# Four edits at the edges of a fused norm, latent-attention and gated-FFN kernel on eight cores

## The chip, the cores and the metric

The kernel runs on the 8 cores of one Trainium2 chip, one launch for all of them. The metric is device time in microseconds of the slowest core. Cores do not talk to each other: each takes one batch element and half of its query rows (every second block of 128 tokens), and reads all keys of that batch element.

## The reference, cut to what matters

```python
xn = layernorm(x)                                   # x: 4 x 2048 x 4096, no scale or shift
c_q = xn @ w_q_down                                 # 1536
q_nope, q_rope = c_q @ w_q_up_nope, rope(c_q @ w_q_up_rope)     # 32 heads x 128, 32 x 64
c_kv, k_rope = xn @ w_kv_down, rope(xn @ w_k_rope)  # 512, and 64 shared by all heads
scores = (q_nope @ wuk_h) @ c_kv.T + q_rope @ k_rope.T          # / sqrt(192), causal softmax
out_h = (probs @ c_kv) @ wuv_h.T                    # 32 heads x 128
s = concat(out_h) @ w_out                           # 4096 x 4096
g = silu(xn @ (qweight * scale + zero).T + bias)    # 4096 x 4096, one scale and zero per 128 inputs
y = x + s * g
```

## The kernel before, in words

Each engine has its own program, written out by hand; semaphores tie them. Data goes through four stages.

**Prologue** (0 to about 210 us). The 2048 rows of x arrive as 16 blocks t of 128 rows, each in two halves of 1 MB (`load_half`, on SP's queue, six buffers `xa`). VectorE (DVE) takes the statistics (L471), ScalarE (ACT) normalises into `xnb` (L420), TensorE (PE) transposes with an identity in four pieces q of 8 tiles (`turn_rows`, L543, three PSUM buffers `ps_x`), DVE and ACT copy the pieces to `xnT_own`. `latent(t, q)` multiplies a piece with a quarter of the key weights `wkv_bf` (four loads of 1152 KB by POOL's queue, which casts float32 to bfloat16) into `ps_ka` and `ps_kb` (L557, L559). The next step rotates and transposes the result (`latent_row`, `rotary_row`, `transpose_latent`). In the loop over t, PE does `turn_rows(t, q)` and then `latent(t - 1, q)`. DVE works in order: in step t it copies piece q of block t, and between these copies it takes the statistics of block t + 2:

```python
if t < 16 and q < 3:
    ve.wait_ge(a_xtr, n + 1)
    ve.tensor_copy(xnT_of(t)[:, 8 * q:8 * q + 8, :], ...)
if t + 2 < 16:
    statistics(t + 2, 2 * q)
    statistics(t + 2, 2 * q + 1)
```

The own 1024 normalised rows, turned, are stored to a DRAM scratch `xn_scr` (8 MB) for the last stage.

**Query down-projection** (to about 384 us): 768 matmuls of 512 columns, L595.

**Attention** (to about 1303 us), 32 heads h with 8 slots p, s = 8h + p. Per slot PE computes scores (L711, L712), DVE masks and takes the maximum (`maxima`), ACT exponentiates into P (`exponentials`), SP transposes P into PT by DMA (L986), and PE multiplies with v four slots later (`values`, L725). Projections of the next head fill PE between them (`project_k`, `project_q`, `project_v`, `project_r`), all through two PSUM banks that count up in groups (`groups_before`, `own_groups_done`, `rotary_group` name the group numbers). `project_r(j, hf)` makes the rotary queries of a pair of heads for half the rows; DVE rotates them (`rotate`) and SP transposes them (`turn_queries`). The first pair's second half is made in slot 1 of head 0 and is needed in slot 4.

**Last stage** (16 column blocks oc of 256). PE does 256 matmuls of the attention output with `wo_r` (four pieces kc of 64; L788 for the very first piece, L1060) and 256 of the normalised rows `xnT` with `wg_r` (L1081). `wo_r` is loaded and cast by POOL's queue. The quantised weights arrive in `q_st` (1 MB), DVE dequantises them to `w_nat` (L1144), and SP transposes them by DMA to `wg_r` (L971): `turn_weights(b)` waits for the dequantised piece, issues the load of q_st for piece b + 2, waits for a free `wg_r` and issues two transposes. After each half of a block PE waits for its own last matmul and then signals the fourth buffer free:

```python
pe.wait_ge(sp_mm, 4 * (oc + 1))
pe.nop().then_inc(wo_used, 1)
```

The first loads of the last stage (a quarter of `xnT`, two of q_st, the scales `scz` and the bias `bias_bc`) stand in SP's queue in slot 250 of 256, between transposes of P; the other quarters of xnT are in SP's queue among the first weight transposes. Their places in SBUF belong to attention until then, so each has a wait.

## Time and profile before

| | |
|---|---|
| median of three runs | 2240.67 us (2239.55 to 2241.15) |
| profiled execution, its own time | 2243.96 us |
| span of its slowest core (5), first to last instruction | 2242.4 us |
| spans of the eight cores | 2231.2 to 2242.4 us |
| PE busy (slowest core) | 2102.5 us, 94% of the span |
| DVE / ACT / POOL busy | 1094.6 / 691.8 / 82.2 us |
| moved by DMA, slowest core | 358.06 MB, mean 160 GB/s |

How to read it: the profile is of one execution, on the slowest core. A row of the view of waits says which engine and line waited for which, how long in total, how often, and the longest. A row of the timeline says start, length, engine, line, operation, the count of merged instructions, and in brackets the idle time before it with what ended it. SPq is the issuing of a DMA by SP. A row of windows says, for a stretch, busy time and count of each engine, the granted TensorE clock, the busy share of the DMA engines and their GB/s.

### The profile page before, as it was taken

What the parts mean: (1) busy time and instruction counts of PE and PEld (TensorE: products, weight loads), DVE (VectorE), ACT (ScalarE), POOL (GpSimd) and SP (SyncE); (2) the same over time, 40 slices, a digit from 0 to 9 for tenths busy, and PEclk for the clock granted to TensorE, in tenths of its full rate; (3) what the DMA queues carried; (4) which work ended last, traced back from release to release, by engine and by line L of the source; (5) the groups of instructions that cost most, each with busy time, mean ns of one, the idle gap of its engine ahead of it and who ended that gap; (6) DMA issues with size and microseconds to landing.
All of it is one profiled execution on the core that took longest, in us unless ns stands there. A gap on an engine that the chain in (4) does not pass through costs nothing.

```text
span 2242.4 us, 48934 instructions; the slowest of 8 cores (2231.2 to 2242.4 us)
## 1 busy us (share of the span) xinstructions
PE 2102.5 (94%) x19040; PEld 1596.6 (71%) x19040; DVE 1094.6 (49%) x2288; ACT 691.8 (31%) x1099; POOL 82.2 (4%) x134
## 2 busy tenths in 40 slices
PE   0999999899999999999999577999999999999998
PEld 0887444566666666666666366888888888888887
DVE  2884000466666666666666434444444444444442
ACT  1564001455555555555555300000000000000000
POOL 0000000000000000000000000000000000000000
PEclk9999999999999999999999789999999999999999
DMA  9867542699999988988987999999999999999992
GB/s 205 274 222 195 108 77 40 82 136 138 138 137 134 139 134 136 137 131 133 138 129 119 189 196 232 193 186 186 189 191 192 183 184 187 186 191 191 192 188 53
DMA packets 613281, 358.06 MB, mean 160 GB/s; under 512 B 497088, under 2 KB 567104, under 8 KB 606272
## 3 DMA queue, kind: packets, MB, share of 16 engines
q1 hardware_dynamic: 535232, 243.25, 58.3%
q0 software_dynamic: 43008, 78.13, 24.9%
q10 hardware_dynamic: 34816, 33.56, 5.1%
q8 instruction: 157, 2.57, 0.5%
q14 instruction: 68, 0.56, 0.1%
HBM read 286.17 MB, written 25.17 MB: 139 GB/s over the span
## 4 chain that ended last, share of the span: by engine, by line
PE 90%; SPq 4%; DMA 3%; issue 1%; DVE 1%; ACT 0%; POOL 0%; DVEq 0%; ACTq 0%; POOLq 0%
PE ps_all L1081 19%; PE ps_all L1060 19%; PE ps_all L595 7%; PE ps_all L649 7%; PE ps_all L711 6%; PE ps_all L725 6%; PE ps_all L712 5%; PE ps_all L669 5%; PE ps_all L658 5%; PE ps_all L681 4%; PE ps_ka L557 3%; PE ps_kb L559 3%; SPq L971 2%; PE ps_x L543 1%; DMA xa<-x_ln 1%
## 5 line engine op out<-in xcount | busy, mean ns | idle before, releaser
L1081 PE MATMUL ps_all<-wg_r,xnT 128*128 128x256 bf16 x4096 | 454.3, 274 | 27.4 <-DMA wg_r<-w_nat 11.0
L1081 PEld LDWEIGHTS ps_all<-wg_r,xnT 128*128 128x128 bf16 x4096 | 401.6, 98 | 80.1 <-issue 31.9
L1060 PE MATMUL ps_all<-wo_r,oT 128*128 128x256 bf16 x4032 | 442.7, 273 | 7.3 <-PE ps_all L1081 7.3
L1144 DVE TENSOR_SCALAR w_nat<-q_st,scz 128x128 bf16<-128x128 int32 x1024 | 267.6, 346 | 368.1 <-DMA wg_r<-w_nat 368.1
L1060 PEld LDWEIGHTS ps_all<-wo_r,oT 128*128 128x128 bf16 x4032 | 393.5, 98 | 56.4 <-issue 11.1
L907 ACT ACTIVATE P<-ps_all,negm 128x2048 bf16<-128x2048 f32 (+7 forms) x256 | 312.8, 1223 | 250.6 <-DVE negm L838 250.6
L838 DVE TENSOR_REDUCE negm<-ps_all 128x1 f32<-128x2048 f32 (+7 forms) x256 | 347.7, 1358 | 82.7 <-PE ps_all L712 65.9
L711 PE MATMUL ps_all<-kn,qn 128*128 128x512 bf16 (+1 forms) x640 | 230.4, 360 | 18.6 <-DMA qr<-qr_row 7.9
L712 PE MATMUL ps_all<-krT,qr 128*128 128x512 bf16 (+1 forms) x640 | 225.6, 360 | 0.0
L835 DVE TENSOR_TENSOR ps_all<-ps_all,mask_sb 128x256 f32<-128x256 f32 x256 | 110.2, 431 | 188.9 <-PE ps_all L712 185.7
L725 PE MATMUL ps_all<-v,PT 128*128 128x128 bf16 x2304 | 173.1, 221 | 23.2 <-DMA PT<-P 23.2
L725 PEld LDWEIGHTS ps_all<-v,PT 128*128 128x128 bf16 x2304 | 149.6, 99 | 62.8 <-issue 25.6
L1121 ACT ACTIVATE gb_t<-gb_t 128x512 f32<-128x512 f32 x64 | 40.3, 630 | 485.0 <-DVE gb_t L1155 459.1
L649 PE MATMUL ps_all<-c_qT,wh 128*128 128x512 bf16 x768 | 176.5, 380 | 0.0
L595 PE MATMUL ps_all<-xnT_own,wqd_bf 128*128 128x512 bf16 x768 | 166.1, 379 | 1.6 <-ACT c_qT L462 1.6
L1117 ACT CAST s_keep<-ps_all 128x512 bf16<-128x512 f32 x64 | 37.3, 585 | 354.6 <-PE ps_all L1060 354.6
L595 PEld LDWEIGHTS ps_all<-xnT_own,wqd_bf 128*128 128x128 bf16 x768 | 75.0, 98 | 91.9 <-issue 1.7
L669 PEld LDWEIGHTS ps_all<-wh,c_kvT 128*128 128x128 bf16 x2048 | 123.6, 98 | 22.6 <-issue 0.2
L669 PE MATMUL ps_all<-wh,c_kvT 128*128 128x128 bf16 x2048 | 135.1, 219 | 0.0
L658 PE MATMUL ps_all<-c_kvT,wh 128*128 128x512 bf16 x512 | 131.1, 379 | 1.4 <-ACT qn L887 1.4
L557 PE MATMUL ps_ka<-wkv_bf,xnT_own 128*128 128x288 bf16 x512 | 129.6, 289 | 0.0
L559 PE MATMUL ps_kb<-wkv_bf,xnT_own 128*128 128x288 bf16 x512 | 129.6, 289 | 0.0
(64 smaller groups left out, 1487.8 us busy)
## 6 DMA issues: line engine op xcount, KB each, us to landing
q_st<-q_t SPq DMA_DIRECT2D x64, 1024.0 KB, 10.2
xa<-x_ln SPq DMA_DIRECT2D x32, 1024.0 KB, 7.4
wo_r<-wout_t POOLq DMA_DIRECT2D x64, 512.0 KB, 11.7
wh<-wh_t POOLq DMA_DIRECT2D x32, 640.0 KB, 9.1
x_t<-x_ln ACTq DMA_DIRECT2D x64, 256.0 KB, 4.5
out_own<-x_t ACTq DMA_DIRECT2D x64, 256.0 KB, 3.6
wqd_bf<-wqd_t POOLq DMA_DIRECT2D x12, 1024.0 KB, 8.7
xnT<-xn_scr SPq DMA_DIRECT2D x4, 2048.0 KB, 21.7
```

The costliest lines, as they stand in the source:

```text
L595: mm = pe.matmul(bank(5 + n % 2), wqd_bf[(m + 2) % 4][:, K * 128:K * 128 + 128], xnT_own[:, K * NT + t * 512:K * NT + t * 512 + 512], star ...
L649: mm = pe.matmul(out, wh[h % 2][:, K * 128:K * 128 + 128], c_qT[:, K * NT + t * 512:K * NT + t * 512 + 512], start=(K == 0), stop=(K == 11))
L658: mm = pe.matmul(out, wh[h % 2][:, 1536 + K * 128:1536 + K * 128 + 128], c_kvT[:, K * SEQ + t * 512:K * SEQ + t * 512 + 512], start=(K == ...
L669: mm = pe.matmul(out[:, u * 128:u * 128 + 128], c_kvT[:, K * SEQ + pos * 128:K * SEQ + pos * 128 + 128], wh[h % 2][:, 2048 + K * 128:2048 ...
L711: pe.matmul(out, q_n, kk, start=True, stop=False)
L712: pe.matmul(out, q_r, rr, start=False, stop=True).then_inc(s_mm, 1)
L725: mm = pe.matmul(bank(7)[:, (p % 4) * 128:(p % 4) * 128 + 128], PT[i][:, j * 128:j * 128 + 128], v[h % 2][:, pos[j] * 128:pos[j] * 128 + 128],
L838: ve.tensor_reduce(negm[h % 2][:, p:p + 1], ps_all[:, 512 * fb:512 * fb + 256 * (i + 1)], axis=AX.X, op=ALU.max, negate=True).then_inc(s_m ...
L907: ac.activation(P[i][:], ps_all[:, 512 * fb:512 * fb + 256 * (i + 1)], AF.Exp, bias=negm[h % 2][:, p:p + 1], accum_out=sums[h % 2][:, p:p ...
L1060: mm = pe.matmul(bank(rt // 2)[:, (rt % 2) * 256:(rt % 2) * 256 + 256], oT[:, K * NT + rt * 128:K * NT + rt * 128 + 128], wo_r[b % 4][:, k ...
L1081: mm = pe.matmul(bank(4 + rt // 2)[:, (rt % 2) * 256:(rt % 2) * 256 + 256], xnT[:, K * NT + rt * 128:K * NT + rt * 128 + 128], wg_r[b % 4] ...
L1144: op = ve.tensor_scalar(out=w_nat[b % 2][:, w:w + 128], in0=q_st[b % 2][:, w:w + 128], scalar1=scz[oc % 2][:, col:col + 1], scalar2=scz[oc ...
```

## The change

1. **Prologue.** SP issues four halves of x at once; halves 4 and 5 (and the key tables) wait for the first quarter of the key weights, halves 6 and on for the third. POOL issues quarters 0 and 1 when half 2 has landed, quarters 2 and 3 when half 4 has. PE does no `latent` in step 1; in step 2 it does `latent(0, q)` and `latent(1, q)` behind each `turn_rows(2, q)`. The rows of blocks 0 and 1 are rotated in step 3. The query tables and the mask are loaded after the last half of x.
2. **First rotary queries.** `project_r(0, 1)` moves from slot 1 of head 0 to just behind `project_r(0, 0)`, ahead of the first scores; the group numbers, `rotate(1)` and `turn_queries(1)` follow. POOL's third load of rotary weights is therefore let go by group 2 and not by group 10.
3. **Last stage's first loads.** q_st, scz and bias_bc for the first two pieces are issued by ACT in slot 249, the four quarters of xnT by ACT after the last exponential. xn_scr is laid out as 4096 rows of 1024 and not as 128 of 32768: 2 KB pieces both ways. POOL's third and later loads of wo_r wait for the last exponential. ACT waits at the start of attention until xn_scr is stored.
4. **No own waits on PE.** The 32 waits of PE for its own last matmul, with their NOPs, go; POOL and SP wait for `sp_mm` and `gp_mm` for the fourth buffer.

```diff
-    xn_scr = nc.dram_tensor("xn_scr", [128, 32 * NT], BF16, kind="Internal").ap()
+    xn_scr = nc.dram_tensor("xn_scr", [D, NT], BF16, kind="Internal").ap()
...
         def groups_before(h):
             if h == 0:
-                return 6
+                return 7
...
-            return groups_before(h) + (6 if h == 0 else 3)
+            return groups_before(h) + (5 if h == 0 else 3)
...
-            return (0, 9)[n] if n < 2 else own_groups_done(n - 2) + 2
+            return n if n < 2 else own_groups_done(n - 2) + 2
...
-            load_half(0)
-            load_half(1)
-
-            sp.wait_ge(xa_ld[0], 16)
-            sp.wait_ge(xa_ld[1], 16)
-            load_half(2)
-            load_half(3)
+
+            for u in range(4):
+                load_half(u)
+            sp.wait_ge(wkv_ld[0], 16)
+            load_half(4)
+            load_half(5)
             sp.dma_start(out=cosk[:], in_=cos_k[:]).then_inc(tab_ld, 16)
             sp.dma_start(out=sink[:], in_=sin_k[:]).then_inc(tab_ld, 16)
-            sp.wait_ge(wkv_ld[1], 16)
-            load_half(4)
-            load_half(5)
+            sp.wait_ge(wkv_ld[2], 16)
+            for u in range(6, 32):
+                sp.wait_ge(a_norm, u - 5)
+                load_half(u)
...
-            gp.wait_ge(xa_ld[0], 16)
-            gp.wait_ge(xa_ld[1], 16)
             for k in range(4):
+                if k == 0:
+                    gp.wait_ge(xa_ld[2], 16)
+                if k == 2:
+                    gp.wait_ge(xa_ld[4], 16)
...
-                    if t >= 1:
+
+                    if t == 2:
+                        latent(0, q)
+                    if t >= 2:
                         latent(t - 1, q)
...
             project_r(0, 0)
+            project_r(0, 1)
             project_q(0, 0)
...
                     if p == 1:
-                        if h == 0:
-                            project_r(0, 1)
                         project_q(h, 1)
...
+            def load_quarter(kc):
+                ac.dma_start(out=xnT[:, 8 * NT * kc:8 * NT * kc + 8 * NT].rearrange("p (k n) -> p k n", k=8),
+                             in_=xn_scr.rearrange("(k p) n -> p k n", p=128)[:, 8 * kc:8 * kc + 8, :]
+                             ).then_inc(xr_ld[kc], 16)
+
+            ac.wait_ge(xs_st, 16)
+            skip_rotary()
...
+                    if h == H - 1 and p == 1:
+
+                        for b in range(2):
+                            ac.dma_start(out=q_st[b][:].rearrange("p (t n) -> p t n", t=4),
+                                         in_=q_t[0, b].rearrange("t k p n -> p (t k) n")
+                                         ).then_inc(qs_ld[b], 16)
+                            ac.dma_start(out=scz[b][:], in_=scz_t[b]).then_inc(sz_ld[b], 16)
...
+            load_quarter(0)
+            ac.wait_ge(s_mm, 20 * H)
+            load_quarter(1)
+            ac.wait_ge(pv_mm, NSLOT)
+            load_quarter(2)
+            ac.wait_ge(o_ld[1], 16 * H)
+            load_quarter(3)
...
-                if s == NSLOT - 6:
-                    sp.wait_ge(pj_mm, own_groups_done(31))
-                    sp.wait_ge(xs_st, 16)
-                    load_rows(0)
...
             for b in range(64):
-                if b >= 4:
-                    gp.wait_ge(wo_used, b - 3)
+                if b >= 4 and b % 4 < 3:
+                    gp.wait_ge(wo_used, 3 * (b // 4 - 1) + b % 4 + 1)
+                elif b >= 4:
+                    gp.wait_ge(sp_mm, b - 3)
+                if b == 2:
+                    gp.wait_ge(s_exp, NSLOT)
...
-                pe.wait_ge(sp_mm, 4 * (oc + 1))
-                pe.nop().then_inc(wo_used, 1)
...
-                pe.wait_ge(gp_mm, 4 * (oc + 1))
-                pe.nop().then_inc(wg_used, 1)
```

The program of PE at its start, before and then in the changed kernel (x32 are the four pieces of one block's `turn_rows`; `xnb_77` and `xnb_78` are the two buffers of normalised rows, so the third row of the change is piece 0 of block 2):

```order
L543 MATMUL ps_x<-ident,xnb_77 128x128 x32
L543 MATMUL ps_x<-ident,xnb_78 128x128 x8
L557 MATMUL ps_ka<-wkv_bf,xnT_own 128x288
L559 MATMUL ps_kb<-wkv_bf,xnT_own 128x288
L557 MATMUL ps_ka<-wkv_bf,xnT_own 128x288
```

```order
L548 MATMUL ps_x<-ident,xnb_77 128x128 x32
L548 MATMUL ps_x<-ident,xnb_78 128x128 x32
L548 MATMUL ps_x<-ident,xnb_77 128x128 x8
L562 MATMUL ps_ka<-wkv_bf,xnT_own 128x288
L564 MATMUL ps_kb<-wkv_bf,xnT_own 128x288
```

All of block 1 and a first piece of block 2 now stand ahead of the first product with the key weights.

DVE's program at the same place, in the changed kernel, where its rows are the same as before but for line numbers (`xa_83` and `xa_84` hold halves 4 and 5, `xa_79` and `xa_80` then halves 6 and 7; the five COPY rows are pieces 0, 1, 2 of block 0 and pieces 0, 1 of block 1):

```order
L522 COPY xnT_own<-ps_x 128x8x128
L473 BN_STATS stats<-xa_83 128x6 x2
L522 COPY xnT_own<-ps_x 128x8x128
L473 BN_STATS stats<-xa_83 128x6 x2
L522 COPY xnT_own<-ps_x 128x8x128
L473 BN_STATS stats<-xa_84 128x6 x4
L478 BN_AGGR aggr_56<-stats 128x2
L480 RECIPROCAL rstd_60<-sd_58 128x1
L482 SCALAR_TENSOR_TENSOR nmr_62<-aggr_56,rstd_60 128x1
L522 COPY xnT_own<-ps_x 128x8x128
L473 BN_STATS stats<-xa_79 128x6 x2
L522 COPY xnT_own<-ps_x 128x8x128
```

Nothing moved here: the copy of piece 1 of block 1 stands behind statistics of half 6.

SP's program in the last slots of attention, before (PT_121 is slot 250, PT_116 is slot 251):

```order
L986 DMA_TRANSPOSE PT_121<-P_113 128x14x128
L976 DMA xnT<-xn_scr 128x8192
L1000 DMA q_st_127<-q_t 128x4x512
L1000 DMA q_st_128<-q_t 128x4x512
L1003 DMA scz_131<-scz_t 128x128
L1004 DMA bias_bc_133<-bias_t 128x256
L1003 DMA scz_132<-scz_t 128x128
L1004 DMA bias_bc_134<-bias_t 128x256
L986 DMA_TRANSPOSE PT_116<-P_108 128x4x128
```

and ACT's program in the changed kernel, from the exponential of slot 249 to that of slot 251:

```order
L913 ACTIVATE P_107,sums_53<-ps_all,negm_51 128x256
L893 ACTIVATE qn_96<-ps_all 128x512
L904 CAST v_100<-ps_all 128x512
L959 DMA q_st_127<-q_t 128x4x512
L962 DMA scz_131<-scz_t 128x128
L963 DMA bias_bc_133<-bias_t 128x256
L959 DMA q_st_128<-q_t 128x4x512
L962 DMA scz_132<-scz_t 128x128
L963 DMA bias_bc_134<-bias_t 128x256
L913 ACTIVATE P_113,sums_53<-ps_all,negm_51 128x1792
L913 ACTIVATE P_108,sums_53<-ps_all,negm_51 128x512
```

Seven loads have left SP's queue here; six of them stand in ACT's, ahead of the exponential of slot 250, and the seventh (a quarter of xnT) behind that of slot 255.

## Rows read from the trace of the kernel before

**Rows 1.** Waits of PE: total us, times, longest us.

```profile
PE ps_x L543 <- DVE xnT_own L517: 32.2, 2, 22.8
PE ps_all L725 <- DMA PT<-P: 23.2, 4, 12.0
PE ps_all L1081 <- DMA wg_r<-w_nat: 11.0, 1, 11.0
PE ps_all L1081 <- DMA xnT<-xn_scr: 8.7, 1, 8.7
PE ps_all L711 <- DMA qr<-qr_row: 7.9, 1, 7.9
PE ps_all L1081 <- PE ps_all L1060: 7.7, 16, 0.5
PE ps_all L1060 <- PE ps_all L1081: 7.3, 15, 0.6
```

**Rows 2.** Timeline of PE: one of the 32 half blocks of the last stage.

```profile
2149.51 28.11 PE L1081 MATMUL ps_all<-wg_r,xnT 128*128 128x256 bf16 x256 [0.48 <-PE ps_all L1060]
```

**Rows 3.** The page's costliest groups: the gated half (busy us, mean ns).

```profile
L1081 PE MATMUL ps_all<-wg_r,xnT 128*128 128x256 bf16 x4096 | 454.3, 274 | 27.4 <-DMA wg_r<-w_nat 11.0
```

**Rows 4.** Waits of all engines, and of SP's queue: two of the last stage.

```profile
POOL wo_r L1041 <- PE ps_all L1060: 697.4, 43, 59.6
...
SPq L964 <- DVE w_nat L1144: 127.0, 22, 14.8
```

**Rows 5.** Timeline of head 0: SP's second `turn_queries`, and PE's slot 4.

```profile
407.76 1.19 SPq L953 DMA_TRANSPOSE qr<-qr_row  x1
...
421.77 0.59 PE L711 MATMUL ps_all<-kn,qn 128*128 128x512 bf16 x1 [7.93 <-DMA qr<-qr_row]
```

**Rows 6.** Window behind that wait.

```profile
421.70:426.60 4.90, 4.83 (x24) 2.90 (x25) 2.19 (x2) 0.08 (x1) 0.00 (x0) 0.50 0.46 92
```

**Rows 7.** Timeline of the prologue's first 64 us.

```profile
12.71 2.28 POOL L399 DMA_DIRECT2D wkv_bf<-wkv_t  x4 [11.19 <-DMA xa<-x_ln]
...
37.50 1.13 SPq L363 DMA_DIRECT2D xa<-x_ln  x2
...
53.77 1.29 DVE L471 BATCH_NORM_STATS2 stats<-xa 128x6 f32<-128x512 f32 x2 [21.96 <-DMA xa<-x_ln]
...
55.79 1.01 PE L543 MATMUL ps_x<-ident,xnb 128*128 128x128 bf16 x8 [22.82 <-DVE xnT_own L517]
...
63.33 0.61 PE L543 MATMUL ps_x<-ident,xnb 128*128 128x128 bf16 x8
```

**Rows 8.** Windows of the prologue: key weights with tables, then x alone.

```profile
26.00:40.00 14.00, 1.01 (x8) 0.77 (x8) 3.80 (x8) 5.18 (x4) 0.00 (x0) 1.00 0.99 176
...
60.00:80.00 20.00, 20.00 (x194) 16.69 (x193) 17.84 (x40) 11.96 (x11) 0.00 (x0) 1.00 0.99 333
```

**Rows 9.** Timeline of SP's queue from slot 250; then ACT's exponential of slot 250.

```profile
1265.62 2.74 SPq L1000 DMA_DIRECT2D q_st<-q_t  x2
...
1275.96 4.25 SPq L986 DMA_TRANSPOSE PT<-P  x1
...
1305.10 17.22 SPq L971 DMA_TRANSPOSE wg_r<-w_nat  x2
...
1255.37 1.75 ACT L907 ACTIVATE P<-ps_all,negm 128x1792 bf16<-128x1792 f32 x1 [3.13 <-DVE negm L838]
```

**Rows 10.** Timeline of PE, from slot 254 into the last stage.

```profile
1272.46 1.65 PE L725 MATMUL ps_all<-v,PT 128*128 128x128 bf16 x14 [7.73 <-DMA PT<-P]
...
1292.78 3.62 PE L788 MATMUL ps_all<-wo_r,oT 128*128 128x256 bf16 x16
...
1340.63 9.20 PE L1081 MATMUL ps_all<-wg_r,xnT 128*128 128x256 bf16 x64 [8.68 <-DMA xnT<-xn_scr]
1360.86 16.31 PE L1081 MATMUL ps_all<-wg_r,xnT 128*128 128x256 bf16 x128 [11.03 <-DMA wg_r<-w_nat]
```

**Rows 11.** Windows: the passage from attention to the last stage, and a piece of it.

```profile
1254.00:1366.00 112.00, 64.00 (x513) 51.12 (x511) 32.42 (x97) 11.18 (x17) 4.01 (x6) 0.76 1.10 221
1302.00:1334.00 32.00, 29.47 (x269) 25.96 (x266) 4.68 (x17) 3.53 (x5) 2.97 (x4) 1.00 1.18 146
```

More of the change, by code:

```diff
@@ L383, in _ @@
             sp.dma_start(out=mask[:], in_=mask_d[:]).then_inc(att_ld, 16)
-            for u in range(6, 32):
-                sp.wait_ge(a_norm, u - 5)
-                load_half(u)
             sp.wait_ge(a_cp, 48)
             sp.wait_ge(a_cp3, 16)
-            sp.dma_start(out=xn_scr[:], in_=xnT_own[:]).then_inc(xs_st, 16)
+            sp.dma_start(out=xn_scr.rearrange("(k p) n -> p k n", p=128),
+                         in_=xnT_own[:].rearrange("p (k n) -> p k n", k=32)).then_inc(xs_st, 16)
         @blk.gpsimd
@@ L443, in _ @@
             for t in range(18):
+                if t == 3:
+                    latent_row(0)
+                    latent_row(1)
                 if t + 1 < 16:
@@ L450, in _ @@
                             ).then_inc(a_cp3, 1)
-                if t >= 2:
+                if t >= 4:
                     latent_row(t - 2)
@@ L511, in _ @@
                 for q in range(4):
-                    if q == 1 and t >= 2:
+                    if q == 0 and t == 3:
+                        rotary_row(0)
+                        rotary_row(1)
+                    if q == 1 and t >= 4:
                         rotary_row(t - 2)
@@ L741, in _ @@
                     if p == 0:
-                        copied_out(5 if h == 0 else groups_before(h) - 3)
+                        copied_out(6 if h == 0 else groups_before(h) - 3)
                         pe.wait_ge(qr_ld[0], 16 * (h // 2 + 1))
@@ L858, in _ @@
             rotate(0)
+            rotate(1)
             for h in range(H):
@@ L865, in _ @@
                         outputs(done // 4)
-                    if p == 1 and h == 0:
-                        rotate(1)
                     if p == 3 and h < 30:
@@ L932, in _ @@
                     if p == 1:
-                        if h == 0:
-                            skip_rotary()
                         keep_q(h, 1)
@@ L973, in turn_weights @@
                         in_=w_nat[b % 2][:, ot * 1024:ot * 1024 + 1024]).then_inc(wT_ld[b % 4], 16)
-            def load_rows(kc):
-                sp.dma_start(out=xnT[:, 8 * NT * kc:8 * NT * kc + 8 * NT],
-                             in_=xn_scr[:, 8 * NT * kc:8 * NT * kc + 8 * NT]).then_inc(xr_ld[kc], 16)
             turn_queries(0)
+            turn_queries(1)
             for s in range(NSLOT):
@@ L987, in _ @@
                                        in_=P[i][:]).then_inc(pt_ld[i], 16)
-                if p == 1 and h == 0:
-                    turn_queries(1)
                 if p == 3 and h < 30:
@@ L994, in _ @@
                     turn_outputs(done // 4)
-                if s == NSLOT - 6:
-                    sp.wait_ge(pj_mm, own_groups_done(31))
-                    sp.wait_ge(xs_st, 16)
-                    load_rows(0)
-                    for b in range(2):
-                        sp.dma_start(out=q_st[b][:].rearrange("p (t n) -> p t n", t=4),
-                                     in_=q_t[0, b].rearrange("t k p n -> p (t k) n")).then_inc(qs_ld[b], 16)
-                    for oc in range(2):
-                        sp.dma_start(out=scz[oc][:], in_=scz_t[oc]).then_inc(sz_ld[oc], 16)
-                        sp.dma_start(out=bias_bc[oc][:],
-                                     in_=bias_t[oc:oc + 1, :].to_broadcast([128, 256])
-                                     ).then_inc(b_ld[oc], 16)
             sp.wait_ge(s_mm, 20 * H)
@@ L1038, in _ @@
             for b in range(64):
-                if b >= 4:
-                    gp.wait_ge(wo_used, b - 3)
+                if b >= 4 and b % 4 < 3:
+                    gp.wait_ge(wo_used, 3 * (b // 4 - 1) + b % 4 + 1)
+                elif b >= 4:
+                    gp.wait_ge(sp_mm, b - 3)
+                if b == 2:
+                    gp.wait_ge(s_exp, NSLOT)
                 gp.dma_start(out=wo_r[b % 4][:].rearrange("p (k n) -> p k n", k=4),
```

11 lines of the change are left out of this document (5 added, 6 removed).

## The prediction

> **What bounds the kernel now.** I read the page first: PE is busy for 94% of the span, so a change pays only where PE stands idle or where its clock is low. The view of PE's waits says where that is [rows 1]. The seven rows shown make 98 us, and each of the four edits aims at one or more of them: the prologue (L543), head 0 (L711 for qr), the passage into the last stage (L725 for PT, L1081 for xnT and for wg_r), and 31 waits of PE for itself (15.0 us in the last two rows). Then I read the timeline around each wait, to see what was late, and the windows, to see whether the DMA engines had room. The reader should see two kinds of wait. Head 0 and the seams wait because of an order or of a wait in PE's own program, and that goes with the edit. The prologue and the passage wait while the DMA engines are full, and an order changes only who is served first. A measurement of this kernel can tell about 0.2% (4.5 us) from no change.
>
> **Edit 4, the seams.** A half block is 256 matmuls in 28.11 us [rows 2]. The last of them lasts 0.27 (mean 274 ns, [rows 3]), so their spacing is (28.11 - 0.27) / 255 = 0.109 us. At a seam the next matmul starts 0.27 + 0.48 = 0.75 us after the last one; without the own wait it should start after 0.109. That is 0.64 us at each of 31 seams. The first seam, in block 0, lies ahead of the waits for xnT and wg_r and gives nothing, so 30 x 0.64 = **-19.2**. Inside a half PE waits for three landings that have long come, and the 28.11 us show no gap for them, so the waits that stay cost nothing. The buffers are given free at the same matmul as before. What is late next: a block becomes 1.3 us shorter of 57.2, while POOL waits for PE for 697 us in all and SP for DVE for 127 [rows 4], 8 a block, so nothing is. Bounds: 0.48 a seam (-14.4) to 0.65 (-20).
>
> **Edit 2, the rotary queries.** The second half of the first pair is transposed from 407.76; PE wants it 7.93 us ahead of 421.77, 6 us later, and stands until it has landed [rows 5]. Behind the wait the clock is at its lower level: 4.9 us of PE's stretch at 0.50, 1.2 GHz [rows 6], of which half, 2.45 us, is the clock's. In the change the same 48 matmuls stand ahead of the first scores. They cost there what they cost in slot 1, so slot 1 ends when it did; DVE and SP have nothing else to do while `rotate(1)` and its transpose run, and the transpose now has all of slots 0 to 3. The first exponentials come later by these 48 matmuls, and with them the first PT; PE wants that only behind the scores of slot 4. ACT's wait for the stored scratch is met long before. POOL's third load of rotary weights leaves the stretch in which PT is transposed. So I take 7.93 + 2.45 = **-10.4**. Bounds: -4, if a late PT takes the place of the queries, to -11.
>
> **Edit 1, the prologue.** PE does little until 55.79, when DVE's copy lets it go; DVE had stood 21.96 us for half 4, which SP had issued only at 37.50, after quarter 1 of the key weights [rows 7]. From 60 on PE is busy throughout, 20.00 of 20 us [rows 8], so the edit is worth what it moves that start, and what work it takes out from behind it. Prices: x alone moves at 333 GB/s [rows 8], a half of 1.05 MB in 3.15 us. Key weights with a few tables move at 176 GB/s [rows 8], a quarter of 1.18 MB in some 6.8 us. In both stretches the DMA engines are 0.99 busy. Which transfer opens the stream now? PE's first product stands behind piece 0 of block 2; that needs the PSUM buffer of piece 1 of block 1, whose copy stands in DVE's program behind statistics of half 6. And half 6 is held until quarter 2 has landed. By then this must have moved: seven halves (22), four quarters (27, since half 6 shares the engines with the last one), two tables (1.6), the start-up (two halves had come at about 12.2 and not 6.3, [rows 7], so 6), and about 1 us in which POOL's first quarter is not yet flowing: 57.8. Before, half 4 came at 53.8. So the stream starts 4.0 us later, at 59.8. Ahead of it now lie all four pieces of block 1, of which one took 1.01 us and a later one 0.61 with its tail [rows 7]; so 2.5 us less lie behind it. The two blocks of `latent` in step 2 are work that was there before; for the two rotations that now stand together in step 3 I add 0.5. Sum: 4.0 - 2.5 + 0.5 = **+2**. Bounds: -4, if half 6 overtakes the last quarter entirely, to +6, if it comes last.
>
> **Edit 3, the passage.** SP stands in slot 250 with seven loads; from 1265.62 to 1275.96, 10.3 us, it issues six of them, and the transpose of slot 251 waits behind [rows 9]. PE's waits of 7.73 us [rows 10] and 12.0, the longest for PT [rows 1], follow. Edit 3 takes this away and gives other company: the two q_st loads run from about 1253 on ACT's queue, beside POOL's first two wo_r and the transpose of slot 250. I take the first product with wo_r (1292.78 before, [rows 10]) to come some 6 us earlier, half of the longest wait. ACT issues six loads ahead of the exponential of slot 250. A load cost SP 0.57 us where its queue was free [rows 7], six 3.4, and ACT stands idle there for 3.13 [rows 9]: 0.3 on the path, at most 10.3 - 3.1 = 7. But the end of the passage is set elsewhere. PE goes on at 1360.86, when the third wg_r lands [rows 10], and from 1254 to 1366 the DMA engines are 1.10 busy and move 221 GB/s, 24.7 MB [rows 11]. The changed kernel has the same bytes to move, so PE's last waits move only by what idle the DMA engines lose; and two wo_r (1 MB), held until the last exponential, shift work to later. I take **-3**, near the end where volume decides, as the share is over 1 throughout. Bounds: -11, if all of SP's 10.3 us reach the path, to +8, if all transposes of wg_r run like the second pair (17.22 us of issuing, [rows 9], in a window with only 146 GB/s, [rows 11]): four take 69 us, PE uses four in 28, and 20 of the difference are already paid [rows 10], half of the rest is hidden by the earlier start.
>
> In this passage SP, ACT and POOL share DMA engines that are full [rows 11]. The Trainium skill, "DMA: Bandwidth & Descriptors", section "Issuing engines are not separate DMA queues", says that DMAs issued from the scalar, sync or gpsimd engine all end on the same 16 engines and interleave. By that rule alone the bytes decide, edit 3 would give 0 and the sum would be -27.6 in place of -30.6; rows 11 agree as far as a share over 1 can.
>
> **Sum.** -19.2 - 10.4 + 2 - 3 = -30.6 against the profiled 2243.96, that is 2213.4. That execution is 3.3 us above the median of 2240.67, so the median should be **2210**.
>
> **Rivals.**
> (a) *The passage is a chain and not a volume*: with SP free, PT and then wg_r come earlier, and it gives 10 more. For it: SP spends 10.3 us on six loads [rows 9]. Against: the share of 1.10. 2200; chance 0.20.
> (b) *The prologue gains*: half 6 slips in ahead of the last quarter, -4 in place of +2. For it: nothing but that queues may not share evenly. 2204; 0.10.
> (c) *The bytes decide*: edit 3 gives 0. Against: SP's queue was in the way of PT whatever the bytes [rows 9]. 2213; 0.08.
> (d) *The seams don't close*: something else that the own wait covered holds PE there, and half of the 19.2 is lost. Against: the slack of rows 4. 2220; 0.06.
> (e) *Slower*: transposes of wg_r on SP's queue alternate with xnT, now in 2 KB pieces on ACT's queue, and with wo_r on POOL's. Pieces 0 to 3 follow one another through two buffers w_nat. The second pair took 17.22 us with mainly POOL's loads beside it [rows 9]; with a third queue half as much again is 26. Then four take 104 us against the 28 in which PE uses them and the 20 already paid: +56 in place of -3, 2269. It decides from 21.5 us a piece (4 x 21.5 - 48 = 38, the 27.6 of the other edits, 4.5 to be seen, and the 6 of the earlier start). Against: once its 8 MB are in, xnT is gone from the other queues. 0.02.
>
> **How the numbers follow.** The forecast has the rest, 0.54. The low end, 2198, is (a) with 2 us more from the other terms; the high end, 2222, is +6 in the prologue, -6 in head 0 and 0 in the passage, and holds (d) too. Outside lie some 2 in 10. For anything but faster (below 2236) 26 us must be lost again: 0.96 faster, 0.02 same, 0.02 slower.
>
> **What would show it.** In the profile of the changed kernel: no waits of L1081 and L1060 for each other, and half blocks 27.95 us apart; no wait for qr in head 0, and the clock at 1.00 there; the stream of the prologue starting at 59 to 61, behind DVE's statistics of half 6; the first product with wo_r some 14 us earlier (2 - 10.4 - 6); and waits for xnT and wg_r in block 0 of 22 us or more together. The prediction is wrong if the stream starts before 56, if a wait for PT stands in head 0, or if block 0 of the last stage ends over 11 us earlier, or any later, counted from the start of head 31.

## The result, and the profile after

The changed kernel takes **2225.3 us** (median of 4 runs, 2224.89 to 2225.85) against 2240.53 for the kernel before in the same comparison: a ratio of 0.9933, 95% interval [0.9915, 0.9950]. It is faster, by half of what was forecast (15.2 us and not 30.6; 2210 was forecast), and outside the range (2198 to 2222).

In some executions the cores of one die, or of both, run at a lower granted clock (0.82 to 0.97 against 0.98 to 0.99) and take longer, so the times are those of undisturbed executions, and of e5 to e8 and e12 only cores 4 to 7 are read in the profile, of e10 only the time.

The span of every core was cut at four points of PE's program; medians over the eight cores, one profiled execution of each kernel:

```
stretch (us)                                              before   after   change  forecast
start to the first matmul of the down-projection (L603)    217.1   221.6    +4.5      +2
down-projection                                            168.9   168.9     0         0
first rotary projection (L689) to last value proj. (L677)  866.1   857.0    -9.1     -10.4
"the passage": from there to block 1 of the last stage     120.9   128.5    +7.6      -3
block 1 to the last matmul                                 857.0   838.3   -18.7     -19.2
```

Three of the five went about as forecast; the passage has the wrong sign. The last row holds 29 of the 30 seams that the forecast counted; the 30th ends the passage. The profiled execution lasted 2224.3 us on its slowest core, core 3 (before: core 5). Its waits of PE (total us, times, longest us):

```profile
PE ps_x L548 <- DVE xnT_own L522: 33.8, 5, 14.5
PE ps_all L733 <- DMA PT<-P: 22.7, 2, 13.1
...
PE ps_all L1072 <- DMA oT<-o_row: 14.7, 1, 14.7
PE ps_all L1091 <- DMA wg_r<-w_nat: 7.4, 1, 7.4
```

Against [rows 1], the waits for qr, for xnT and of PE for itself are gone, the wait for PT is what it was in sum, and there is a new one: 14.7 us for oT. (Left out are the first wait of the launch, 19.4 us for xnb, which was 19.6, and smaller ones; those for the exponentials, P, went from 6.3 to 10.1 us in all, which nothing here explains.) The seam, in PE's timeline (start, us, what):

```profile
2104.84 28.11 PE L1072 MATMUL ps_all<-wo_r,oT 128*128 128x256 bf16 x256
2132.79 28.11 PE L1091 MATMUL ps_all<-wg_r,xnT 128*128 128x256 bf16 x256
```

Half blocks start 2132.79 - 2104.84 = 27.95 us apart, with no wait in brackets [rows 2]. In head 0 the window of [rows 6] now reads 1.00 for the clock, its higher level, where it was 0.50:

```profile
421.70:426.60 4.90, 4.83 (x38) 2.77 (x36) 3.39 (x5) 4.08 (x7) 0.00 (x0) 1.00 0.50 95
```

The stream of the prologue starts behind DVE's statistics of half 6, as forecast, at 61.0; 59.8 was forecast, and it was 55.79 before [rows 7]:

```profile
58.98 1.29 DVE L473 BATCH_NORM_STATS2 stats<-xa 128x6 f32<-128x512 f32 x2 [13.35 <-DMA xa<-x_ln]
```
```profile
61.01 1.01 PE L548 MATMUL ps_x<-ident,xnb 128*128 128x128 bf16 x8 [14.22 <-DVE xnT_own L522]
```

That is the earliest of the eight cores: over all of them the stream starts at 61.0 to 65.4, median 63.4, and before it started at 55.8 to 60.1, median 58.1.

The passage on PE, which answers to [rows 10]:

```profile
1269.40 1.65 PE L733 MATMUL ps_all<-v,PT 128*128 128x128 bf16 x14 [9.52 <-DMA PT<-P]
...
1277.42 3.62 PE L795 MATMUL ps_all<-wo_r,oT 128*128 128x256 bf16 x16
...
1298.75 1.01 PE L733 MATMUL ps_all<-v,PT 128*128 128x128 bf16 x8 [13.14 <-DMA PT<-P]
...
1331.26 9.40 PE L1072 MATMUL ps_all<-wo_r,oT 128*128 128x256 bf16 x64 [14.74 <-DMA oT<-o_row]
1340.49 14.14 PE L1091 MATMUL ps_all<-wg_r,xnT 128*128 128x256 bf16 x128
1362.03 16.36 PE L1091 MATMUL ps_all<-wg_r,xnT 128*128 128x256 bf16 x128 [7.40 <-DMA wg_r<-w_nat]
```

and on SP's and ACT's queues in the same time [rows 9]:

```profile
1278.41 8.00 SPq L989 DMA_TRANSPOSE oT<-o_row  x1
1286.56 0.50 SPq L995 DMA_DIRECT2D q_st<-q_t  x1
1287.11 27.89 SPq L1002 DMA_TRANSPOSE wg_r<-w_nat  x2
1315.11 4.75 SPq L989 DMA_TRANSPOSE oT<-o_row  x1
```
```profile
1274.35 1.02 ACTq L918 DMA_DIRECT2D xnT<-xn_scr  x2
```

The first product with wo_r does come 15.4 us earlier, about as forecast. But PE then waits for the values' last PT, and again for oT of the last head's second half (`turn_outputs(63)`, "oT(63)" from here on; oT(62) is its first half), which stands in SP's queue behind a q_st load and the first two transposes of wg_r. Those two took SP 27.89 us to issue. What was late first is the last PT. SP issued it at 1275.64, just behind the two quarters of xnT on ACT's queue, and it landed 23.0 us later:

```profile
PT<-P SPq DMA_TRANSPOSE x1, 23.0
oT<-o_row SPq DMA_TRANSPOSE x1, 24.7
```

Before, the same transpose landed 3.4 us after its issue at 1291.68:

```profile
PT<-P SPq DMA_TRANSPOSE x1, 3.4
```

and from 1290 to 1302, while it and the first pair of transposes of wg_r ran, SP's was the only one of the three queues that moved anything:

```profile
q1 hardware_dynamic: 5851, 2.36, 89.3%
```

In the changed kernel the queues from 1287 to 1299 were (packets, MB, share; q10 is ACT's, q0 POOL's, q1 SP's):

```profile
q10 hardware_dynamic: 919, 1.85, 55.6%
q0 software_dynamic: 753, 0.74, 40.7%
q1 hardware_dynamic: 916, 0.23, 14.7%
```

ACT's queue and SP's move the same *number* of packets, in 2 KB pieces and in 256 B pieces (0.23 MB / 916). POOL's fewer are those of a queue that ran empty at 1298.8; while all three had work, from 1294 to 1297, the three numbers are nearly equal:

```profile
q0 software_dynamic: 267, 0.27, 53.4%
q10 hardware_dynamic: 258, 0.53, 45.3%
q1 hardware_dynamic: 260, 0.07, 16.8%
```

SP's pieces in this time are those of the last PT, until it landed at 1298.6. The first pair of wg_r moves only behind it, behind oT(62) and behind q_st, which landed at 1308.9 (22.3 us after its issue); so the 27.89 us of issuing show how long the queue's backlog was, and not what the pair costs. The theory after this reading was: small pieces on a queue of their own take turns with SP's transposes, turn for turn. The experiments confirm only part of it.

### The profile page after: what moved, and what is told of

It is laid out like the page before. It is cut to its first block, busy times and chain, and to the rows that moved or that the text cites. A ratio compares the mean times of both kernels' runs of the same rounds, so it can differ in the third digit from the quotient of the medians.

```text
span 2224.3 us, 48870 instructions; the slowest of 8 cores (2219.5 to 2224.3 us)
## 1 busy us (share of the span) xinstructions
PE 2100.3 (94%) x19040; PEld 1600.7 (72%) x19040; DVE 1094.7 (49%) x2288; ACT 692.4 (31%) x1099; POOL 82.5 (4%) x134
## 4 chain that ended last, share of the span: by engine, by line
PE 91%; DMA 4%; SPq 3%; issue 1%; DVE 1%; ACT 0%; ACTq 0%; DVEq 0%; POOLq 0%
PE ps_all L1091 19%; PE ps_all L1072 19%; PE ps_all L603 7%; PE ps_all L657 7%; PE ps_all L719 6%; PE ps_all L733 6%; PE ps_all L720 6%; PE ps_all L677 5%; PE ps_all L666 5%; PE ps_all L689 4%; PE ps_ka L562 3%; PE ps_kb L564 3%; SPq L1002 2%; DMA xa<-x_ln 2%; PE ps_x L548 1%; DMA wkv_bf<-wkv_t 1%
## 5 line engine op out<-in xcount | busy, mean ns | idle before, releaser
L1072 PE MATMUL ps_all<-wo_r,oT 128*128 128x256 bf16 x4032 | 445.2, 273 | 14.7 <-DMA oT<-o_row 14.7
L733 PE MATMUL ps_all<-v,PT 128*128 128x128 bf16 x2304 | 173.4, 221 | 25.7 <-DMA PT<-P 22.7
```

The source lines that it names most:

```text
L733: mm = pe.matmul(bank(7)[:, (p % 4) * 128:(p % 4) * 128 + 128], PT[i][:, j * 128:j * 128 + 128], v[h % 2][:, pos[j] * 128:pos[j] * 128 + 128],
L1072: mm = pe.matmul(bank(rt // 2)[:, (rt % 2) * 256:(rt % 2) * 256 + 256], oT[:, K * NT + rt * 128:K * NT + rt * 128 + 128], wo_r[b % 4][:, k ...
```

## The experiments

Each kernel is compared with the kernel before on the same chip. "Passage" is the stretch of the table above, median over the cores, with its range; e5 to e8 have no time to compare, only the passage of cores 4 to 7 (the changed kernel: 129.0 there). The theories and their letters are in the expectations.

**e1, edit 3 undone.** In the changed kernel:
```
-            load_quarter(0) ... load_quarter(3)      (and the six loads in ACT's slot 249)
+                if s == NSLOT - 6:  load_rows(0), q_st, scz, bias_bc     (SP, as before)
+            load_rows(1) ... load_rows(3)                                (SP, as before)
                                                    (and xn_scr in 128 rows of 32768, as before)
-                if b == 2:
-                    gp.wait_ge(s_exp, NSLOT)
```


> The changed kernel with edit 3 undone: first loads of the last stage on SP's queue as before, scratch in rows of 32768, no hold on wo_r; edits 1, 2 and 4 kept. Theory A (edit 3 costs, because the two quarters of xnT on ACT's queue starve the last transposes of P and of the output, and these hold the third piece of wo and the weight transposes): the passage from the last projection of values to block 1 goes back from some 130 us to some 121 to 126, so the time is 6 to 9 us below the changed kernel's 2225, about 2217. Theory B (the bytes decide the passage, and the loss is elsewhere): within 2 us of 2225.


Ratio 0.9885 [0.9866, 0.9905], 2213.8 to 2215.8 us; passage 117.6 (114.0 to 119.8). Edit 3 costs some 10 us. The last PT landed 3.2 us after its issue (median over the cores; 23.1 in the changed kernel), and SP's first pair of transposes of wg_r went out without a backlog:
```profile
1289.39 5.73 SPq L977 DMA_TRANSPOSE wg_r<-w_nat  x2
1295.56 1.17 SPq L964 DMA_TRANSPOSE oT<-o_row  x1
```
5.73 us of issuing and not 27.89, and oT(63) is issued 20 us sooner; PE waits for it no more.

**e2, edit 1 undone.** The prologue as before.


> The changed kernel with edit 1 undone: prologue as before, edits 2, 3 and 4 kept. Theory A (the stream of the prologue opens with half 6 of x, which now lands 5 us later than half 4 did, and 2.5 us of turning have moved ahead of it): the first query down-projection starts 2 to 3 us earlier than in the changed kernel and the time is about 2222.5. Theory B (edit 1 gains as such and the passage or head 0 lost more than their rows show): 2225 or above.


0.9919 [0.9903, 0.9936]; the down-projection starts at 216.0 and not 221.6, so edit 1 costs 5.6 there. Passage 125.8.

**e3, xnT later.** In the changed kernel:
```
+            ac.wait_ge(pv_mm, NSLOT)
             load_quarter(0)
-            ac.wait_ge(s_mm, 20 * H)
             load_quarter(1)
-            ac.wait_ge(pv_mm, NSLOT)
```


> The changed kernel with the first two quarters of xnT held on ACT's queue until the last product with P is done; nothing else. Theory A (these 4 MB starve the transpose of the last P): the 13 us wait for PT in the last slot goes, o_row comes 13 us earlier, the wait for oT before the fourth piece of wo shrinks from 14.7 us to under 5; xnT comes later by some 6 us, which block 0 may feel; 3 to 8 us faster than the changed kernel, 2217 to 2222. Theory B (bytes decide): the waits move but block 1 starts at the same time, 2224 to 2226.


0.9911 [0.9891, 0.9931], two executions; passage 122.6 (116.4 to 126.8). By the ratio that is 5 us less than the changed kernel, within the two intervals. PE's waits in its slowest core:
```profile
PE ps_all L1071 <- DMA oT<-o_row: 23.4, 1, 23.4
...
PE ps_all L733 <- DMA PT<-P: 9.7, 3, 7.7
```
With the quarters held, the last PT landed after 6.2 us (median) and not 23.1: what had made it late is the 4 MB beside it. The wait for PT fell, but the wait for oT grew where under 5 was expected. The quarters now ran beside the first pair of wg_r and oT(63) instead, and PE reached that part of the chain earlier.

**e4, edit 1 with PE's program as before.** The loads of the changed prologue, `latent(0)` in step 1:
```
-                if t >= 4:                     (ACT: latent_row; the same for DVE's rotary_row)
+                if t >= 2:
-                    if t == 2:
-                        latent(0, q)
-                    if t >= 2:
+                    if t >= 1:
                         latent(t - 1, q)
```


> The changed kernel with its new order of loads in the prologue, but PE, DVE and ACT in the order of before: latent(0) in step 1 beside the turning of block 1, latent(1) in step 2. Theory A (the new order of loads is sound, and what costs is that both latents stand behind the gate of half 6): latent(0) runs from 40 us on and ends with the last quarter of the key weights, about 59, so one latent of 7.8 us less lies behind the gate at 61: the down-projection starts 6 to 8 us earlier than in the changed kernel, about 2218. Theory B (something else sets the prologue's end, such as the rate at which x arrives): no earlier than 2 us.


0.9904 [0.9887, 0.9920]; passage 124.0; the down-projection starts at 212.2, 9.4 earlier than in the changed kernel and 4.9 earlier than before. PE in its prologue:
```profile
41.79 1.01 PE L542 MATMUL ps_x<-ident,xnb 128*128 128x128 bf16 x8 [15.31 <-DVE xnT_own L516]
...
52.49 0.28 PE L556 MATMUL ps_ka<-wkv_bf,xnT_own 128*128 128x288 bf16 x1 [3.03 <-DMA wkv_bf<-wkv_t]
...
60.54 0.40 PE L556 MATMUL ps_ka<-wkv_bf,xnT_own 128*128 128x288 bf16 x1 [3.91 <-DMA wkv_bf<-wkv_t]
```
PE works on the quarters of the key weights as they land and waits 6.94 us in two pieces, where the changed kernel stands until 61. The early loads are good (4.9 us); `latent(0)` a step later throws their gain away.

**e5 and e6, whose part of edit 3 is it.** e5 is e4 with edit 3 undone; e6 is e5 with the six loads (two each of q_st, scz, bias_bc) in ACT's slot 249:
```
+                    if h == H - 1 and p == 1:
+                        for b in range(2):
+                            ac.dma_start(out=q_st[b] ...)   (then scz[b], bias_bc[b]; gone from SP)
```


> Two findings together: new order of loads in the prologue with PE, DVE and ACT in the order of before, and edit 3 undone; edits 2 and 4 kept. If the two places are independent, the down-projection starts at 212 us as in e4 and the passage takes 118 as in e1: 2225.3 - 9.4 - 9.5 = 2206, faster than both kernels. If the earlier start brings another collision, over 2210.

> e5, with only the six small first loads (q_st, scz, bias_bc) moved to ACT's queue in slot 249; the quarters of xnT stay on SP's queue in 16 KB pieces, wo_r is not held. Theory A1 (what costs in edit 3 is the xnT on a queue of its own; the six loads as such help, since SP no longer spends 10 us on them ahead of a transpose of P): the passage is 2 to 8 us shorter than e5's, 2198 to 2204. Theory A2 (the six loads beside the transpose of slot 250 cost as much as they free): within 2 us of e5.


Passages 117.9 (115.1 to 119.4) and 119.7 (116.2 to 122.9): of edit 3 the six loads cost nothing that shows, and gain nothing either, though they free SP of the 10.3 us of [rows 9].

**e7 and e13, 16 KB pieces.** The changed kernel with the scratch of x laid out as before:
```
-    xn_scr = nc.dram_tensor("xn_scr", [D, NT], BF16, kind="Internal").ap()
+    xn_scr = nc.dram_tensor("xn_scr", [128, 32 * NT], BF16, kind="Internal").ap()
```


> The changed kernel with the scratch laid out as before, so that xnT comes in 128 pieces of 16 KB a quarter on ACT's queue, not in 1024 of 2 KB. Theory A (the queues take turns piece for piece, so a 256 byte piece of a transpose waits for one piece of each other queue): with 16 KB pieces two quarters are 16 turns per DMA engine and not 128; the last P waits for all 4 MB, some 10 us, and not longer, and lands no later than in the changed kernel; the passage changes by -4 to +4 us. Theory C (turns by bytes): no change at all in when PT and wg_r land, within 1 us. A third outcome, a passage over 8 us longer, would say that the small pieces were what kept the transposes alive.


e7: passage 119.6 (116.4 to 129.7), 9 less, against the -4 to +4 expected. e13 is the same kernel again, on all cores of another chip, timed:


> The same kernel as e7: the changed kernel with the scratch of x in rows of 16 KB, so that its loads on ACT's queue are in 16 KB pieces. Theory T (small pieces on a queue of their own take turns from SP's transposes, and that is the loss): passage 118 to 121 over the eight cores against 128.5, ratio about 0.990 (2217 us), as with edit 3 undone. Theory O (only the order in SP's queue counts, and e7 misled because its chip was disturbed): passage 126 to 130, ratio 0.993 (2225).


0.9927 [0.9897, 0.9956]; passage 123.6 (120.1 to 136.3). The middle core gains 5, the slowest nothing, and the time is the changed kernel's. In the slowest core PE waits 27.5 us for wg_r in place of oT, and the last PT is as late as in the changed kernel (median 23.5 us from issue to landing, 23.1 there). The queues of that core from 1287 to 1299, and then from 1288 to 1291, while all three had work:
```profile
q0 software_dynamic: 683, 0.68, 46.9%
q10 hardware_dynamic: 146, 2.02, 45.5%
q1 hardware_dynamic: 677, 0.17, 14.7%
```
```profile
q10 hardware_dynamic: 61, 1.00, 92.5%
q0 software_dynamic: 55, 0.06, 12.2%
q1 hardware_dynamic: 60, 0.02, 3.9%
```
Turn for turn holds here too, 61, 55 and 60 pieces, but ACT's are of 16 KB, and a turn lasts so long that SP's queue moves 60 pieces in 3 us where it moved 260 beside 2 KB pieces. ACT's 4 MB are through in fewer turns, but each is longer, and the last PT lands no sooner. So e7's 9 us don't stand as the price of the piece size.

**e8, wo_r not held.** POOL's `wait_ge(s_exp, NSLOT)` ahead of the third wo_r taken out.


> The changed kernel without POOL's wait for the last exponential: the first four wo_r go out together as before. Theory A (xnT on its own queue is what costs, the hold is neutral or bad, since it puts 1 MB of casts beside the last transposes): PT of slot 250 lands a few us later, that of slot 255 some 8 us earlier; the passage shortens by 0 to 4 us, 2221 to 2225. If the hold helps as meant: 2227 or more.


Passage 126.5 (123.0 to 127.1), 2.5 less than the changed kernel's 129.0.

**e9 and e10, 2 KB pieces on SP's queue.** e9 is e5 again, timed; e10 is e9 with the scratch and the four loads in the pieces of edit 3, but on SP's queue.


> The kernel of e5 again, to be timed (e5's clocks were low on one die): new order of loads in the prologue with latent(0) in step 1, edits 2 and 4, edit 3 undone. If the two places are independent: 2225.3 - 9.4 - 9.5 = 2206, a ratio of 0.984 to 0.986 to the kernel before. Over 2212 would say that the two collide.

> e9 with one thing changed: the scratch in 4096 rows of 1024, so that xnT comes in pieces of 2 KB, but on SP's queue, where the transposes are too. Theory L (the small pieces cost wherever they run, because the DMA engines move them more slowly beside POOL's): the passage is 4 to 8 us longer than e9's 118. Theory T (they cost only on a queue of their own, where every piece is a turn taken from the transposes): within 2 us of e9's.


0.9870 [0.9842, 0.9898] and 0.9863 [0.9842, 0.9884]; e9's passage is 118.5 (114.3 to 124.1). e9's ratio is a little above the 0.984 to 0.986 expected of two independent findings, by less than its interval. In one queue with the transposes the small pieces cost nothing that shows; the intervals could hide some 8 us.

**e11, edit 4 alone**, put into the kernel before.


> The kernel before with edit 4 alone. Seams theory: from the start of block 1 to the last matmul 838.3 us in place of 857.0, nothing else moves but the seam in block 0: 2240.5 - 19 = 2221 to 2222. If the own waits covered something that comes up only at this speed without the other edits: 2226 or more.


0.9917 [0.9901, 0.9932], 2220.9 to 2222.2; block 1 to the last matmul 838.3, and the passage 118.7. The seams are worth 18.7, or 0.64 at each of 29.

**e12 and e18, q_st behind the transposes.** e9 with one load moved in `turn_weights`:
```
-                if b + 2 < 64:
-                    sp.dma_start(out=q_st[b % 2] ...)
                 for ot in range(2):
                     sp.dma_start_transpose(out=wg_r[b % 4] ...)
+                if b + 2 < 64:
+                    sp.dma_start(out=q_st[b % 2] ...)
```


> e9 with the load of q_st put behind the two transposes of wg_r in SP's queue, in every piece of the last stage. Theory O (what is late in the passage is decided by the order in SP's queue: the last transpose of the output and the next pieces stand behind 1 MB loads): passage 3 to 6 us shorter than e9's, about 2201. Theory B (bytes decide there): the transposes come earlier and the dequantising later, within 2 us of e9.

> The same kernel as e12 (edits 2 and 4, the new loads of the prologue with PE's program as before, edit 3 undone, q_st behind the transposes), for its passage on all eight cores. Expected: passage 110 to 113, ratio 0.983 (2203).


e12: 0.9831 [0.9810, 0.9853], passage 111.2 (111.0 to 111.5) against e9's 120.4 on the same cores. e18, the same kernel on another chip: 0.9838 [0.9823, 0.9853], 2201.9 to 2203.9 us, passage 113.9 (108.4 to 115.8). This is the best kernel here, 22 us faster than the changed one. It gains at the end of the passage: PE's waits for xnT and wg_r there are 4.3 and 8.9 us (medians), after 5.1 and 12.2 in e9, and it waits for oT in neither. SP's first pair:
```profile
1280.18 2.57 SPq L965 DMA_TRANSPOSE wg_r<-w_nat  x2
1282.79 0.57 SPq L969 DMA_DIRECT2D q_st<-q_t  x1
1286.84 1.18 SPq L955 DMA_TRANSPOSE oT<-o_row  x1
```

**e14 and e15, the same edit in the changed kernel**, alone and with e13's 16 KB pieces.


> The changed kernel with one edit: the load of the next q_st stands behind the two transposes of wg_r in SP's queue and not ahead of them. oT(63) then stands behind the first pair of transposes alone. Theory T alone: the transposes are still slowed by ACT's 2 KB pieces, passage 126 to 130, ratio 0.993. Theory O: the chain of transposes starts a q_st load earlier (about 4 us) each time, passage 120 to 123, ratio 0.990 (2218).

> Both edits of e13 and e14 together. If they are two causes that add: passage 110 to 114, ratio 0.986 (2209). If they are one cause seen twice: passage 118 to 121, the same as the better of the two alone, ratio 0.990 (2217).


e14: 0.9891 [0.9843, 0.9940], passage 121.4 (115.9 to 125.8). Its first pair, without q_st ahead of it, took 15.69 us to issue in place of 27.89:
```profile
1286.24 15.69 SPq L999 DMA_TRANSPOSE wg_r<-w_nat  x2
```
e15: 0.9922 [0.9895, 0.9950], passage 123.8 (116.0 to 133.7). The two don't add. The last PT took 23.5 us to land in e14: the new order does nothing for it. And with the same order of SP's queue, e14 (121.4) still stands 7 to 10 above e18 and e12: edit 3 costs what it cost.

**e16 and e17, early company.** e14 with e3's hold of xnT; then without POOL's hold of wo_r too.


> The changed kernel with the order of e14 (q_st behind the transposes) and the hold of e3 (no xnT quarter ahead of the last values) together. If xnT's early company is what edit 3 costs: passage 113 to 117 (121.4 less the 6 that the hold gave in e3), ratio about 0.987 (2211). If the two act on the same wait for oT: 120 to 123, ratio 0.989 to 0.990 (2216).

> e16 without POOL's wait for the last exponential ahead of its third wo_r. Company early costs: wo_r is company too, but it was gone before the last transposes in the kernel before; passage 111 to 115 (2 to 3 less than e16, as in e8), ratio 0.986 (2209). If the hold protects PT and oT now that nothing else does: 116 to 120, ratio 0.988.


e16: 0.9915 [0.9899, 0.9932], passage 116.0 (113.4 to 126.2), the slowest core again waiting for oT (26.3 us). e17: 0.9899 [0.9885, 0.9914], 118.0 (115.2 to 121.7) where 111 to 115 was expected, no wait for oT over 1.6 us, but 15 to 20.5 for wg_r. The middle cores of e16 come within 2 or 3 of e18; the slowest, which sets the time, don't: its ratio is no better than e14's, and the 0.987 expected was missed.

**The chain in numbers.** Medians over the eight cores; landings in us from the start of the last value projection, PE's waits for oT and for xnT and wg_r in the passage:

```
                              last PT   its issue    oT(63)   passage   wait    wait xnT
                              lands     to landing   lands              oT      and wg_r
before                         42.5        3.2        54.9     120.9     0        17.7
e1, edit 3 undone              41.4        3.2        54.0     117.6     0        16.1
e18, q_st behind, no edit 3    41.8        3.2        54.4     113.9     0        13.2
the changed kernel             52.0       23.1        82.4     128.5    12.1       6.9
e13, 16 KB pieces              52.5       23.5        69.0     123.6     0        15.7
e14, q_st behind               52.4       23.5        77.1     121.4     6.4       5.4
e3, xnT held                   35.2        6.2        76.3     122.6    21.6       6.5
e16, xnT held, q_st behind     35.3        6.6        64.4     116.0    10.5       9.3
```

**What the runs can tell.** The passage of one and the same text of this part of the program differs from execution to execution: kernels with edit 3 as it is gave 128.5, 125.8 (e2) and 124.0 (e4), mean 126.1; kernels without it, q_st ahead, 120.9 (before), 117.6 (e1), 118.5 (e9) and 118.7 (e11), mean 118.9. So edit 3 costs 126.1 - 118.9 = 7.2, and differences under some 4 us between two single kernels decide nothing. By the ratios the cost is (0.9933 - 0.9885) x 2240 = 10.8 in the changed kernel and (0.9904 - 0.9870) x 2240 = 7.6 in e4.

## Why the prediction was wrong

**The passage (edit 3, -3; measured +7.6): the step that failed.** The text said "the changed kernel has the same bytes to move, so PE's last waits move only by what idle the DMA engines lose", and took the mean share over 1 [rows 11] as the sign that volume decides. e12 and e18 refute that even without edit 3: the same bytes, one load behind two transposes instead of ahead of them, 5 (e18 against the mean of 118.9) to 9 us (against e9). What ends the passage is a chain through SP's queue: last PT, o_row, oT(63), and the transposes of wg_r. While other queues have work too, the chain gets one piece for one of each of theirs (260 against 258 and 267). Edit 3 put two quarters of xnT (4 MB) and, by the hold, two wo_r beside the last PT and oT(62), where before no other queue moved anything. The last PT was issued 11 us earlier, as the edit meant, but it took 23.1 us to land and not 3.2, so it came 9.5 us later. Behind it stood oT(62), q_st and the first pair of wg_r, the pair now beside the third quarter and more wo_r, and behind the pair oT(63), which landed 27.5 us later than before. Before, the three later quarters stood in SP's own queue behind the second pair, when oT had gone. Not all of the 27.5 us reach the passage: PE waits 12.1 us for oT, but 10.8 less for xnT and wg_r behind it. Of the 7.6 us lost, 4.9 are idle time of PE (medians 44.2 to 49.1) and 2.6 time in which it works (77.5 to 80.0).

That mechanism stood in the text, as the bound of +8 and as rival (e), "transposes of wg_r on SP's queue alternate with xnT, now in 2 KB pieces on ACT's queue". It had the alternation right and the victims wrong: it priced PE's waits for wg_r, while what came late was the last PT and then oT, which the text never looked for behind the first pair. It had moved the two q_st loads away from PT and did not ask what the quarters of xnT, issued just ahead of the last PT, would do to it. The bound of +8 is also not what its own figures give: 69 - 28 - 20 = 21, of which half is 10.5. And the range did not use it: its high end has 0 for the passage. Rival (a), the chain, was right that the passage is a chain and wrong on its sign, because edit 3 doesn't shorten the chain that ends last: the 10.3 us freed in SP came back at the last PT, and PE awaited PT for 22.7 us in all as against 23.2.

That edit 3 is the loss is shown by e1, that the early xnT is what delays the last PT by e3 and e16, and that the order in SP's queue counts by e12, e14 and e18. How the 7.6 us divide is shown only in part: the six small loads give nothing (e6); without the hold the passage is 2.5 shorter in e8 and 2.0 longer in e17, both within the spread, so its part is not known; the early xnT quarters are 3.5 to 5.4 (e3 against the mean of 126.1, e16 against e14), but e16's time did not follow. The piece size alone is not the cause: 2 KB pieces on SP's own queue cost nothing that shows (e10), and 16 KB pieces on ACT's didn't make the kernel faster (e13). Why the slowest cores of e13 and e16 keep waits of 26 to 27 us stays open.

"The Trainium skill", page "DMA: Bandwidth & Descriptors", section "Issuing engines are not separate DMA queues", by which the three queues share the same 16 engines and interleave, agrees with the nearly equal packet counts (267, 258, 260). The sum drawn from it in the prediction, 0 for edit 3, is not what was measured, as the queue a load stands in decided what it was served beside.

**The prologue (+2; measured +4.5, by e2 5.6).** The mechanism held: the stream waits for half 6. The mis-sized term is the start of the stream: between the two profiled cores it moved by 5.2 us (55.79 to 61.01) and not 4.0, and over the eight cores' medians by 5.4. The work behind it shrank by 2.1 on those two cores (the down-projection starts at 215.9 and 219.0) and by 1.8 in the medians, against the 2.0 that -2.5 + 0.5 assumed. The rest of the 4.5 is the spread of the cores: the mean over them moved by 3.6. What the text didn't weigh is that the edit holds two things that pull apart: e4 shows the loads alone to gain 4.9 and PE's later `latent(0)` to cost 9.4.

**Head 0 (-10.4; measured -9.1).** No wait for qr, the clock at its higher level, as said; no wait for PT took its place. The size was 1.3 too large, within its bounds.

**The seams (-19.2; measured -18.7).** Right: 0.64 a seam; the stretch measured holds 29 of them (29 x 0.64 = 18.6), and the 30th lies at the end of the passage. e11 gives the same alone.

**What would have shown it.** The stream came at 61.0 on the profiled core, at the edge of 59 to 61, and later on the seven others; the first product with wo_r at 15.4 for 14. "Waits for xnT and wg_r in block 0 of 22 us or more together" came out as 7.4, and 14.7 for oT: that the sum is 22.1 is luck, as most of it is for another tile. Block 0 ended later counted from head 31, which the text had named as what would prove it wrong. Sum of the measured terms: 4.5 - 9.1 + 7.6 - 18.7 = -15.7, against -15.2 in the medians; so no large term is missing from the account.

## What to carry to other kernels

A busy share near 1 says that a transfer must wait, not which one: before moving loads between queues, write down the chain of transfers that the bounding engine awaits, in order, and for each what will stand ahead of it in its own queue and what will be in flight beside it in the others. Keep bulk loads in the same queue behind the urgent small ones, where order protects them; a second queue takes that protection away. And where an edit has two parts, time them apart: here the prologue's loads gained 5 us and its new order of PE's work lost 9.

## What the runs showed of the hardware

- Queues with work pending moved about equal numbers of pieces and not of bytes: 260 of 256 B, 258 of 2 KB and 267 of 1 KB in 3 us in the changed kernel; 60 of 256 B, 61 of 16 KB and 55 of 1 KB in 3 us in e13.
- The last transpose of P took 3.2 us from issue to landing with no other queue at work (before), 23.1 us beside two 2 MB loads in 2 KB pieces on ACT's queue and two of POOL's, and 23.5 us with the two in 16 KB pieces (e13); medians over eight cores.
- Order in one queue counts: one 1 MB load directly ahead of two transposes, in place of behind them, stretched their issue from 2.6 us (e18) to 5.4 (e9), and with company in the other queues from 16.2 (e14) to 26.7 (the changed kernel); medians over eight cores. The backlog ahead of a transpose is in its issue time.
- A wait of PE for its own last matmul, with the NOP behind it, costs 0.64 us of a stream of 256-column matmuls each time, as e11 shows without any other edit.
